# Attention and mixture-of-experts kernel: constant Wv and Wp in the linear attention, id scatters split around the third root, token numbers and slots kept per image

### What is the reference?

```python
def conv(x):                       # xf: b, c, 1024
    attn = softmax(q @ k / 4); return gamma * (v @ attn.T) + x
def linear(x):                     # x = LN(t): b, 1024, 128
    h = x @ qkv_w + qkv_b
    h = transpose(h, (0, 2, 1)).reshape(B, 2, 8, 128, 1024); q, v = h[:, 0], h[:, 1]
    attn = einsum('bhdn,dr->bhrd', q, lunchbox) * scale
    res = einsum('bhrd,bhdn->bhnd', attn, v)   # a gate per (head, d), times v
    return res.reshape(B, 1024, 8 * 128) @ proj_w + proj_b
def ffn(x):                        # top 2 of 8 experts, x = LN(t)
    gates = normalised top-2 of softmax(x @ router_w.T)
    return sum_e gates[e] * (silu(x @ w1[e].T) * (x @ w3[e].T)) @ w2[e].T
t = tokens(conv(x)); t = t + linear(LN(t)); t = t + ffn(LN(t))
```

### What was edited?

The gates are taken out of the weights. Wv is turned once at the start and split into two fp32r parts. Per image each head's values are `Wv @ lnT`, and the gate is applied as a per-partition scale when ScalarE and VectorE evict them. The values are then projected with constant Wp blocks in passes of 256 columns, giving the output channel-major (outT), which is turned back by eight transposes. Biases become one column for each head, added to outT. The token numbers (`tok`) and slots (`slots`) have an entry for each image, and GpSimd makes the numbers once. Twelve scatters come before the third root and four behind it. Separate wait instructions (`wait_apart`) become plain waits.

```diff
-            def head_weight(i, hd):
-                pe.wait_ge(norm_step, i * NORM_STEPS + G_STEP[hd // 4])
...
-                for h in range(2):
-                    for n, (g, w) in enumerate(((g_wv_hi, wp_hi), (g_wv_hi, wp_lo), (g_wv_lo, wp_hi))):
-                        last = mm(bank_s[hd % 2][:, h * HALF:(h + 1) * HALF], g[:, hd, :],
-                                  w[:, 4 * h:4 * h + 4, :].rearrange("p k c -> p (k c)"), start=(n == 0), stop=(n == 2))
+            def head_values(i, hd):
...
+                for n, (w, t) in enumerate(((wv_hi, lnT_hi), (wv_lo, lnT_hi), (wv_hi, lnT_lo))):
...
+                    for h in range(2):
+                        last = mm(bank_s[hd % 2][:, h * HALF:(h + 1) * HALF], w[:, hd * C:(hd + 1) * C], t[:, h * HALF:(h + 1) * HALF],
+                                  start=(n == 0), stop=(n == 2))
             def biases(i):
-                for h in range(2):
-                    pe.wait_ge(Cb[h].drained, Cb[h].before(i, "attn"))
-                    for hd in range(4):
-                        mm(bank_c[h][:, hd * C:(hd + 1) * C], g_bv[:, 4 * h + hd:4 * h + hd + 1].broadcast_to([P, P]),
-                           wp_sum[:], start=(hd == 0), stop=False)
+                pe.wait_ge(g_step, i * G_STEPS + G_STEPS)
+                pe.wait_ge(Cb[1].drained, Cb[1].before(i, "bias"))
+                mm(bank_c[1][:, 0:HEADS], wp_sum[:], g_bv[:]).then_inc(Cb[1].filled, 1)
-            def linear_attention(i, h, k):
...
-                for n, (t, w) in enumerate(((lnT_hi, weff_hi), (lnT_hi, weff_lo), (lnT_lo, weff_hi))):
-                    last = mm(bank_c[h][:, :], t[:, k:N:HEADS], w[:, k, 4 * h:4 * h + 4, :].rearrange("p h c -> p (h c)"),
-                              start=False, stop=(k == HEADS - 1 and n == 2))
+            def project_heads(i, pair, ks):
...
+                dst = bank_c[h][:, r * 2 * P:(r + 1) * 2 * P]
+                for k in ks:
+                    for n, (w, v) in enumerate(((wp_hi, vh_hi), (wp_lo, vh_hi), (wp_hi, vh_lo))):
+                        last = mm(dst, w[:, k, :], v[:, 2 * r:2 * r + 2, k * P:(k + 1) * P],
+                                  start=(k == 0 and n == 0), stop=(k == HEADS - 1 and n == 2))
+            def turn_out(i, h):
...
+                for j in range(4):
+                    n = 4 * h + j
+                    last = nc.tensor.transpose(bank_a[h][:, j * C:(j + 1) * C], outT[:, n * P:(n + 1) * P], ident)
...
+            def keep_head_values(i):
+                act.wait_ge(g_step, i * G_STEPS + 2)
...
+                    nc.scalar.activation(vh_hi[:, hd % RING, :], bank_s[hd % 2][:, :], ACT.Copy, scale=g_head[:, hd:hd + 1]).then_inc(vh_high, 1)
...
-            def scatter_ids(i):
-                wait_apart(pool, gate_step, i * GATE_STEPS + SLOT_STEP)
-                for k in range(2 * TILES):
-                    G.indirect_dma_start(ids_dram, bass.IndirectOffsetOnAxis(ap=slots[:, k:k + 1], axis=0),
-                                         tok[:, k:k + 1], None).then_inc(ids_stored, 16)
-
-                wait_apart(pool, ids_stored, 16 * 2 * TILES * (i + 1))
-                G.tensor_scalar(tok[:], tok[:], float(N), None, ALU.add).then_inc(tok_step, 1)
-                pool.wait_ge(tok_step, i + 2)
+            def scatter_ids(i, ks):
+                pool.wait_ge(gate_step, i * GATE_STEPS + SLOT_STEP)
+                for k in ks:
+                    G.indirect_dma_start(ids_dram, bass.IndirectOffsetOnAxis(ap=slots[:, i, k:k + 1], axis=0),
+                                         tok[:, i, k:k + 1], None).then_inc(ids_stored, 16)
...
             def image(i, first=False):
                 for which in range(2):
                     rstds(i, which)
 
                 if not first:
-                    scatter_ids(i - 1)
-                for which in range(2, 4):
-                    rstds(i, which)
+                    scatter_ids(i - 1, range(SCATTERS_FIRST))
+                rstds(i, 2)
+                if not first:
+                    scatter_ids(i - 1, range(SCATTERS_FIRST, 2 * TILES))
+                rstds(i, 3)
```

More of the change, by code:

```diff
@@ L104, in conv_attn_moe_kernel @@
         routerT_s = sb("routerT_s", [P, EXPERTS])
-        weights = sb("weights", [P, 2 * HEADS * HEADS * C])
-        weff_hi, weff_lo = (weights[:, k * HEADS * HEADS * C:(k + 1) * HEADS * HEADS * C].bitcast(F32R)
-                            .rearrange("p (k h c) -> p k h c", h=HEADS, c=C) for k in range(2))
+        weights = sb("weights", [P, 2 * EXPERTS * HID2])
+        vh_hi, vh_lo = (weights[:, k * RING * N:(k + 1) * RING * N].bitcast(F32R)
+                        .rearrange("p (h n) -> p h n", n=N) for k in range(2))
         W13 = EXPERTS * HID2
@@ L135, in conv_attn_moe_kernel, with by_stride @@
         lnT_lo = sb("lnT_lo", [P, N], F32R)
+        outT = lnT
+        def by_stride(half, h):
+            return half[:].rearrange("c (k p) -> c p k", k=HEADS)[:, h * (P // 2):(h + 1) * (P // 2), :]
         ln1_sum = sb("ln1_sum", [P, 2])
@@ L220, in conv_attn_moe_kernel @@
         K = TILES // 2
[L221 to L224, removed]
+        A = [Uses(sem("a_filled0"), sem("a_drained0"), 7 + TILES, qk=0, xt=1, v=2, scores=3, rows=3 + TILES, turned=4 + TILES, ln2=5 + TILES, route=6 + TILES),
+             Uses(sem("a_filled1"), sem("a_drained1"), 6 + TILES, qk=0, xt=1, v=2, scores=3, rows=3 + TILES, turned=4 + TILES, ln2=5 + TILES)]
+        S = [Uses(sem("s_filled0"), sem("s_drained0"), K + 1 + HEADS // 2, scores=0, rank=K, vh=K + 1),
+             Uses(sem("s_filled1"), sem("s_drained1"), K + HEADS // 2, scores=0, vh=K)]
         Cb = [Uses(sem("c_filled0"), sem("c_drained0"), K + 3, pv=0, ln1=K, qsum=K + 1, attn=K + 2),
-              Uses(sem("c_filled1"), sem("c_drained1"), K + 2, pv=0, ln1=K, attn=K + 1)]
+              Uses(sem("c_filled1"), sem("c_drained1"), K + 3, pv=0, ln1=K, bias=K + 1, attn=K + 2)]
         def routed(bank, i, use):
             past = isinstance(i, int) and i == IMAGES - 1
-            first = bank.first["ln2" if "ln2" in bank.first else "rank"]
+            first = bank.first["turned" if "turned" in bank.first else "rank"]
             return i + 1, use, -first if past else 0
@@ new lines, in biases @@
+                pe.wait_ge(Cb[1].drained, Cb[1].before(i, "bias"))
+                mm(bank_c[1][:, 0:HEADS], wp_sum[:], g_bv[:]).then_inc(Cb[1].filled, 1)
+            def project_heads(i, pair, ks):
+                h, r = pair // 2, pair % 2
+                if ks.start == 0:
+                    for s in S:
+                        pe.wait_ge(s.drained, s.after(i, "vh", pair))
+                    if r == 0:
+                        pe.wait_ge(Cb[h].drained, Cb[h].before(i, "attn"))
+                dst = bank_c[h][:, r * 2 * P:(r + 1) * 2 * P]
[3 more added lines that the diff above has]
+                                  start=(k == 0 and n == 0), stop=(k == HEADS - 1 and n == 2))
+                if r == 1 and ks.stop == HEADS:
+                    last.then_inc(Cb[h].filled, 1)
@@ L466, in turn_ln2 @@
+            def turn_out(i, h):
+                pe.wait_ge(Cb[h].drained, Cb[h].after(i, "attn"))
+                pe.wait_ge(A[h].drained, A[h].before(*routed(A[h], i, "turned")))
+                for j in range(4):
+                    n = 4 * h + j
+                    last = nc.tensor.transpose(bank_a[h][:, j * C:(j + 1) * C], outT[:, n * P:(n + 1) * P], ident)
+                last.then_inc(A[h].filled, 1)
             def turn_ln2(i, h):
@@ L493, in pass_routing @@
             def pass_routing():
-                for bank, uses in ((A[0], 2), (A[1], 1), (S[0], 1)):
-                    pe.wait_ge(bank.drained, bank.before(0, "rank" if bank is S[0] else "ln2"))
+                for bank, uses in ((A[0], 3), (A[1], 2), (S[0], 1)):
+                    pe.wait_ge(bank.drained, bank.before(0, "rank" if bank is S[0] else "turned"))
                     pe.sem_inc(bank.filled, uses)
@@ L505, in image @@
                         pass_routing()
+                    if not first and n == 0:
+                        turn_out(i - 1, 1)
                     if not first and n == 3:
@@ L521, in image @@
                 turn_ln1(i, 1)
-                head_sums(i)
                 if not last:
                     project_v(i + 1)
-                for hd in range(HEADS):
-                    head_weight(i, hd)
+                head_values(i, 0)
+                head_sums(i)
+                head_values(i, 1)
+                for hd in range(2, HEADS):
                     if not last:
@@ L529, in image @@
                             scores_by_query(i + 1, n)
+                    head_values(i, hd)
+                    if hd == 2:
+                        biases(i)
                     if hd == 3:
[L531 to L534, removed]
+                        project_heads(i, 0, range(HEADS))
+                    if hd == 5:
+                        project_heads(i, 1, range(HEADS))
                 if not last:
```

(64 more changed lines are left out.)

135 lines of the change are left out of this document (62 added, 73 removed).

### What does the profiler show before the change?

The page is one execution under the profiler, slowest core; times in us unless marked ns, Lnnn a source line. Parts: engine busy times, 40 slices in busy tenths (PEclk is TensorE's granted clock), DMA queues, the critical chain, the costliest instruction groups (busy, mean ns, idle before and its releaser), DMA issues.

```text
span 661.0 us, 8930 instructions
## 1 busy us (share of the span) xinstructions
PE 486.4 (74%) x2785; PEld 414.0 (63%) x2785; DVE 344.8 (52%) x1013; ACT 173.2 (26%) x376; POOL 217.7 (33%) x219
## 2 busy tenths in 40 slices
PE   5789999899688995877821218767886688677748
PEld 3367678777577674866721117666775687677737
DVE  4717874786346963456404784344343444334426
ACT  2132324322322323312201103222222222222224
POOL 0001001107111071111703415655665565555520
PEclk9569999979779897987975557998889978889969
DMA  6000000100002000140022101111111111111157
GB/s 202 0 1 1 0 1 19 47 0 1 0 3 62 1 0 2 33 169 2 0 10 75 32 2 41 41 40 41 45 39 43 41 41 37 45 37 41 41 156 244
DMA packets 23396, 27.06 MB, mean 41 GB/s; under 512 B 5574, under 2 KB 18630, under 8 KB 23208
## 3 DMA queue, kind: packets, MB, share of 16 engines
q1 hardware_dynamic: 17176, 16.98, 8.9%
q0 software_dynamic: 6176, 9.51, 5.0%
HBM read 17.54 MB, written 9.07 MB: 40 GB/s over the span
## 4 chain that ended last, share of the span: by engine, by line
PE 39%; DVE 20%; issue 15%; DMA 9%; POOL 7%; another core or an unknown queue 6%; ACT 4%; SPq 0%; POOLq 0%; DVEq 0%; ACTq 0%
PE bank_c L350 17%; PE bank_s L350 11%; DMA ids_dram<-tok_sb,slots_sb 6%; PE bank_a L350 6%; POOL ids_dram L1210 4%; DVE row_max_sb L805 3%; PE bank_c L584 2%; DVE ln_sb L838 2%; DVE probs_sb L1158 2%; DMA probs_sb<-ln_dram,tok_slot_sb 2%; DVE weights_sb L866 2%; ACT probs_sb L671 1%; DVE tie_sb L920 1%; PE bank_a L568 1%
## 5 line engine op out<-in xcount | busy, mean ns | idle before, releaser
L1153 DVE TENSOR_TENSOR probs_sb<-probs_sb,bank_s 128x341 f32<-128x341 f32 x72 | 36.7, 510 | 119.7 <-issue 72.5
L1246 POOL DMA_INDIRECT y_dram<-probs_sb,id_slot_sb x72 | 71.4, 992 | 75.8 <-DVE tok_slot_sb L1053 37.9
L350 PE MATMUL bank_s<-weights_sb,x_hi_sb 128*128 x288 | 82.1, 370 | 3.5 <-issue 3.5
L1242 POOL DMA_INDIRECT probs_sb<-ln_dram,tok_slot_sb x72 | 69.3, 962 | 33.0 <-issue 19.2
L1205 POOL TENSOR_TENSOR rstd_sb<-var_eps_sb,minus_half_sb 128x4 f32<-128x4 f32 x16 | 16.3, 1016 | 165.6 <-DVE var_eps_sb L832 165.3
L1210 POOL DMA_INDIRECT ids_dram<-tok_sb,slots_sb x48 | 46.7, 973 | 71.6 <-DVE slots_sb L965 38.5
L350 PE MATMUL bank_c<-v_ext_sb,probs_sb 128*128 128x129 f32 x512 | 63.5, 286 | 6.1 <-issue 3.5
L350 PEld LDWEIGHTS bank_c<-v_ext_sb,probs_sb 128*128 128x128 f32 x512 | 62.0, 202 | 8.5 <-issue 7.0
L584 PE MATMUL bank_c<-cst_s_sb,probs_sb 128*114 128x128 f32 x216 | 39.5, 296 | 36.4 <-DVE probs_sb L1158 34.6
L693 ACT CAST weights_sb<-bank_s 128x1024 fp32r<-128x1024 f32 x32 | 32.4, 1013 | 104.9 <-PE bank_s L350 80.0
L805 DVE TENSOR_REDUCE row_max_sb<-bank_a 128x1 f32<-128x512 f32 x64 | 41.3, 686 | 30.9 <-PE bank_a L350 16.7
(11 more groups left out here) (181 smaller groups left out, 928.5 us busy)
## 6 DMA issues: line engine op xcount, KB each, us to landing
probs_sb<-y_dram SPq DMA_DIRECT2D x16, 256.0 KB, 5.0
probs_sb<-in_w_dram SPq DMA_DIRECT2D x1, 2728.0 KB, 9.2
xc_sb<-in_x_dram SPq DMA_DIRECT2D x4, 512.0 KB, 4.1
ln_dram<-ln_sb SPq DMA_DIRECT2D x4, 512.0 KB, 3.6
probs_sb<-ln_dram,tok_slot_sb POOLq DMA_INDIRECT x72
y_dram<-probs_sb,id_slot_sb POOLq DMA_INDIRECT x72
out_dram<-ln_sb SPq DMA_DIRECT2D x4, 256.0 KB, 3.8
ids_dram<-tok_sb,slots_sb POOLq DMA_INDIRECT x48
```

The lines of the kernel that those rows point to most:

```text
L350: return nc.tensor.matmul(bank, lhsT, rhs, start=start, stop=stop)
L1153: V.tensor_tensor(hidden[k % 2][:, 0:HID], silu1[k % 2], bank_s[k % 2][:, H13 + HID:H13 + HID2], ALU.mult).then_inc(hidden_ready, 1)
L1242: G.indirect_dma_start(x_rows[k], None, ln2_dram, bass.IndirectOffsetOnAxis(ap=tok_slot[:, k:k + 1], axis=0)).then_inc(gathered[k], 16)
L1246: G.indirect_dma_start(y_dram, bass.IndirectOffsetOnAxis(ap=id_slot[:, k:k + 1], axis=0), y_rows[k], None).then_inc(scattered[k], 16)
```

### How long did it take before?

| what | before |
|---|---|
| time, median of 3 runs | 666.1 us (663.81 to 667.69) |
| profiled execution, its own time | 662.81 us |
| its span | 661.0 us |
| TensorE matmul busy | 486.4 us (74%), 2785 instructions |
| VectorE busy | 344.8 us (52%), 1013 instructions |
| ScalarE busy | 173.2 us (26%), 376 instructions |
| GpSimd busy | 217.7 us (33%), 219 instructions |
| granted TensorE clock, mean | 0.855 |

### What happened to the run time?

Run time went down by 2.5%.

The changed kernel takes 650.21 us (median of 10 runs, 643.51 to 656.5) where the kernel before takes 664.82 us (10 runs): a ratio of 0.9749, 95% interval 0.971 to 0.9787, which is faster. The forecast was 644 us, 633 to 656.

The account below looks back on a forecast made before the run. Bound above all by VectorE's wait in image 3 for GpSimd's root behind landing scatters. Sum: 666 - 20 - 2 (root waits) - 4 + 6 (linear attention) = 646, lowered to 644 us for dropped vector work; range 633 to 656.

Parts of the forecast that it names:

- 22 us for the ids: GpSimd's root waits: 20 us gained in the last image, together 2 us in images 1 and 2.
- 2 us net of loss for the linear attention: Linear attention: 4 us gained in the last image by an earlier start, 6 us lost over all four images.
- The landing wait of the last image: Image 3, before GpSimd's third root: scatters no longer awaited; 20 us of the 22.7 us wait gained.
- only four scatters between two roots: Last image, GpSimd: after the change only four scatters still stand between the third and fourth root; no separate gain counted.
- For images 1 and 2 the forecast counted 2 us: Same root wait in images 1 and 2: long for VectorE, but TensorE loses only 1.29 us; together 2 us gained.
- Four us earlier in the linear attention of the last image: Product with gated weights can start once the layer norm is turned and split, 294.84 instead of 301.11; 4 us gained.
- The passes of the linear attention: TensorE: 48 passes of 512 columns become 96 of 256, at 0.15 us each 14.4 for 11.8 us.
- 1.5 us of loss per image: Linear attention in each image: more passes and a longer tail through an extra transposition; 6 us lost in all.
- The way named to a slower end: Half-width passes at about 0.3 us in all images while earlier scatters stall evictions: 696 us; slower given 0.03.

### Why was the forecast right in its number and wrong in its terms?

The forecast was 644 us (633 to 656) for 650.21 measured: faster, and inside the range. The main cause of the gain is the id part: alone, with token numbers and slots kept for each image, no wait for the landing and the 16 scatters split into twelve and four, it takes 0.955 of the time before (622.8 us where the kernel before took 651.1). Plain waits ahead of the experts' gathers and scatters bring the ratio from 0.955 to 0.936. The reworked linear attention takes most of that back: with it the ratio is 0.9749, and 0.9695 in a repetition, so it costs 3.4 to 3.9%, 22 to 26 us of 665. In microseconds of 664.8 these are about -30 for the ids, -12.6 for plain waits, and +22 to +26 for the linear attention, where the last is what is left between the kernel without it and the whole change. These ratios come from several chips. On a single chip the kernel with the new linear attention, with the row maxima negated earlier, reached the first gather 23.8 us later than the id part alone, which agrees.

That the sum came out is in part luck. It had 22 us for the ids, nothing for the plain waits, and 2 us net of loss for the linear attention (6 lost, 4 gained). Some 8 us more of gain from the ids and 12.6 us from the plain waits were missing, and so were 20 to 24 us of loss, and these nearly cancel.

- **The landing wait of the last image: right.** VectorE stood 22.66 us idle for a root that GpSimd could make only after its 16 scatters had landed, and 20 us of it were counted as gained, with 2 more in images 1 and 2. With the landing wait removed from the kernel before and all 16 scatters still in one go, the ratio is 0.9645, 23.6 us. In the changed kernel the wait for that root is gone, and the second to the fourth root of the last image take 46.18 us for 67.55.
- **But beside the new linear attention, taking out that wait alone gains nothing.** In the last image the slots are set 6.3 us after the second root, for 19 us before. With 16 scatters in one go the variances for the third root come 42.3 us after the second root, for 37.3 us with the split. By then the scatters have landed. With all 16 scatters in one go, putting the landing wait back changes nothing (657.7 for 657.4 us on one chip). The forecast did not see that the parts overlap.
- **Scatters in one go or split: missing from the sum.** The forecast saw in the split only four scatters between two roots. In fact VectorE and ScalarE stand idle beside a burst: in image 1 ScalarE for 9.61 us before, 7.13 us after 12 scatters in the changed kernel, 11.94 us when 16 are put in one go again. They go on 1 to 2 us after the last packets. Undoing the split gives 0.9645 for 0.955 with the old linear attention, about 6 us, and 1.0079 for the change's 0.9749 with the new one: without the split the whole change would gain nothing. These pairs come from two chips each, so their sizes are less sure than their direction. On one chip the new linear attention without the split took 657.4 us, and with the split and the maxima negated earlier 637.8, where the negation was worth 0.9 us in image 0. For images 1 and 2 the forecast counted 2 us; with the id part alone their stretches are 9.6 and 7.9 us shorter than in the first trace of the kernel before, but part of that may be the chip's.
- **Four us earlier in the linear attention of the last image: given back at once.** The third root comes 37.4 us after the second in the changed kernel (306.64 to 344.07), and the variances for it were ready 41.3 us after before (290.41 to about 331.75): 3.9 us earlier, as counted. From the third to the fourth it is 8.75 us for the 4.63 before, since VectorE waits 4.92 us for the second half of the output.
- **The passes of the linear attention: priced too high, and the stage too low.** A pass of 256 columns was put at 0.15 us and takes 0.117; 96 of them are 11.2 us, for 11.8 of the 48 wide ones. But 1.5 us of loss per image was the mis-sized term: image 0, which has no scatters, lost 8.55 us, and on one chip, with the split and the maxima negated earlier, the stretches up to the weighing of images 1, 2 and 3 lost 5.3, 10.6 and 9.6 us. In the traces of the kernels before and after, from image 0's first head product to the next weighing image 0 takes 52.62 us for 40.88. TensorE has 5.0 us more idle time there, and 6.7 us more busy time at a granted clock of 0.81 for 0.99 (a mean of its two levels, 1.2 and 2.4 GHz, for nearly all at 2.4). The idle time lies at the row maxima and the turned maxima (2.46 and 3.09 us), which the new order interleaves with the heads' evictions. On another chip the same instructions were granted 0.93 and took 49.74 us, so most of the loss, 8.9 of 11.7 us, is there at the higher clock too. Passes were priced as if the clock stayed high, and the order of the waits around them was not priced at all.
- **Which wait of that order costs the most is open.** The negation of the maxima, moved ahead of the last head's eviction, turned them 3.2 us earlier and began the next weighing 0.9 us earlier. How the row maxima are spread over the heads was not tried. That the lower clock follows from the gaps is not shown: with 8.62 us of idle time one chip granted 0.93, and with 7.68 us another granted 0.81.
- **Plain waits: not counted.** The forecast said nothing of them. They take the scatter's start from 0.81 to 0.27 us after the copy that releases it, and the stretch from the first gather to the end from 268.68 to 255.83 us. Separate again in the changed kernel they cost 12.3 us by the ratios on one chip (0.988 for 0.9695). The Trainium skill (Perfetto Trace Analysis, section "DMA Instruction — SWDGE (GPSIMD)") has such an instruction pushed into a wait queue, where it waits for its semaphores. The 0.54 us would fit this if a wait of its own keeps the DMA out of that queue until it is over; no run here shows that.
- **The way named to a slower end** had half-width passes at weight-load pace and scatters that stall evictions. The first did not come (0.117 us). The second is real, but the kernel before has it too (ScalarE idle for 9.61 and 8.84 us in images 1 and 2, for 7.13 and 8.12 us in the changed kernel).

### What carries over to other kernels?

A queue that issues small DMAs and also makes values that others wait for should not wait for its own landings: give each round its own buffers, and count the landings where the data is read. Look beside each burst for idle time on engines that the profile releases by something unknown, and try a shorter burst. A reworked stage is priced by who waits for whom in its new order and by the clock that it then gets, not by the number and width of its passes; and a small edit in a loop of 72 tiles, such as a wait that is no instruction of its own, deserves a term in the sum.

### What did the runs show of the hardware?

The scatter's row ends long before the release of what waits for its landing, and even the packets end before it. In the kernel before, the last issue of image 1 and the instruction that waits for it:

```profile
167.31 0.96 POOL L1210 DMA_INDIRECT ids_dram<-tok_sb,slots_sb  x1 [0.31 <-issue]
186.62 0.27 POOL L1214 TENSOR_SCALAR tok_sb<-tok_sb 128x16 int32<-128x16 int32 x1 [18.35 <-DMA ids_dram<-tok_sb,slots_sb]
```

and its DMA view of 166 to 169.1 us, then of 169.1 to 170.8:

```profile
DMA packets 96, 0.00 MB, mean 1 GB/s; under 512 B 96, under 2 KB 96, under 8 KB 96
...
DMA packets 0, 0.00 MB, mean 0 GB/s; under 512 B 0, under 2 KB 0, under 8 KB 0
```

The Trainium skill (Perfetto Trace Analysis, the same section) says that the profile ends such an instruction when its descriptors are made and not when the data is moved; the rows agree, 0.96 us for the instruction and 19.3 us from its start to the release. The last packets are through by 169.1 us, and what the 17.6 us from there to the release are stays open.

The idle time of ScalarE beside a burst in image 1 ends 1.1 to 1.8 us after the burst's last packets, in three kernels: at 170.81 us for packets until 169.1, at 164.00 for 162.9, and at 167.37 for 165.7. With the id part alone ScalarE has no such gap in image 1, though 12 scatters run there too, so the burst alone is not enough. A fetch of instruction code held back by the burst would be a candidate: in the three kernels one packet of an instruction queue moves just before or up to 4 us before the gap (at 160.3, 153.6 and 151.3 us), and with the id part alone it moves at 170.3 us, behind the burst. But with the plain waits added to the id part it moves at 160.8 us, within the burst, and there is no gap either. So the cause stays open.

The granted clock is not fixed by the instructions: those of image 0 in the changed kernel, up to the weighing of image 1, got 0.81 in two executions of the changed kernel, and 0.93 on another chip in the kernel without the split, which is the same up to there.

The same kernel before took 651.05, 654.31 and 665.45 us on three chips, each within 1.5% in its own runs, so times of experiments from different chips say little without their ratio.
